# Rewriting the second half of a decoder kernel: engine orders, a padded norm sum, a folded layer norm and an in-place position mask

**Profiler page.** The page is one execution under the profiler, slowest core; times in us unless marked ns, Lnnn a source line. Parts: engine busy times, 40 slices in busy tenths (PEclk is TensorE's granted clock), DMA queues, the critical chain, the costliest instruction groups (busy, mean ns, idle before and its releaser), DMA issues.

```text
span 575.4 us, 9204 instructions
## 1 busy us (share of the span) xinstructions
PE 543.5 (94%) x2668; PEld 417.6 (73%) x2668; DVE 460.0 (80%) x1152; ACT 270.9 (47%) x614; POOL 381.4 (66%) x488
## 2 busy tenths in 40 slices
PE   4799999999999999999998999999999999999863
PEld 3588888888888888888876788776666677677621
DVE  5877777776886577777766889999999999999871
ACT  5222222222263122222212468777777777778873
POOL 1666666655555476666656555888888788888665
PEclk9999999999999999999999999999999999999995
DMA  7610110115010101011000111222112222222011
GB/s 230 213 38 19 38 38 19 38 25 217 19 38 19 24 31 38 19 36 38 19 19 0 38 55 38 75 73 63 65 59 75 74 74 75 73 74 76 36 57 73
DMA packets 19597, 33.50 MB, mean 58 GB/s; under 512 B 3513, under 2 KB 3897, under 8 KB 19547
## 3 DMA queue, kind: packets, MB, share of 16 engines
q1 hardware_dynamic: 19547, 32.91, 18.3%
HBM read 24.51 MB, written 8.39 MB: 57 GB/s over the span
## 4 chain that ended last, share of the span: by engine, by line
PE 56%; DVE 25%; issue 9%; POOL 7%; ACT 1%; DVEq 1%; POOLq 1%; DMA 0%; SPq 0%; ACTq 0%
PE bank L879 47%; DVE den L830 4%; DVE bn L600 4%; DVE q_x L805 3%; POOL st L328 3%; PE bank L918 3%; DVE q_x L786 2%; PE bank L1053 2%; DVE F L820 2%; PE bank L1003 1%; DVE att L781 1%; DVE F L847 1%; DVE st L606 1%; DVE den L758 1%; DVE F L838 1%
## 5 line engine op out<-in xcount | busy, mean ns | idle before, releaser
L879 PE MATMUL bank<-wkh,R 128*128 128x512 f32 x384 | 131.2, 403 | 2.7 <-DVE R L594 1.4
L879 PE MATMUL bank<-wqh,R 128*128 128x512 f32 x384 | 132.8, 407 | 0.0
L326 POOL TENSOR_TENSOR st<-st,consts 128x1 f32<-128x1 f32 x96 | 19.6, 204 | 116.9 <-DVE st L610 116.9
L879 PE MATMUL bank<-R 128*128 128x512 f32 x384 | 94.0, 393 | 0.0
L335 POOL TENSOR_TENSOR F<-F 128x256 f32<-128x256 f32 x64 | 58.9, 920 | 50.7 <-DVE F L619 50.5
L879 PEld LDWEIGHTS bank<-wkh,R 128*128 128x128 f32 x384 | 72.9, 190 | 20.2 <-issue 1.9
L618 DVE TENSOR_TENSOR F<-bank,rope_s 128x512 f32<-128x512 f32 x64 | 44.1, 689 | 50.4 <-PE bank L879 50.4
L879 PEld LDWEIGHTS bank<-R 128*128 128x128 f32 x384 | 72.0, 188 | 16.8 <-issue 1.0
L879 PEld LDWEIGHTS bank<-wqh,R 128*128 128x128 f32 x384 | 72.4, 188 | 15.3
L879 PE MATMUL bank<-wkl,R 128*128 128x512 f32 x192 | 76.4, 398 | 0.0
L879 PE MATMUL bank<-wql,R 128*128 128x512 f32 x192 | 75.7, 394 | 0.0
(11 more groups left out here) (105 smaller groups left out, 1085.1 us busy)
## 6 DMA issues: line engine op xcount, KB each, us to landing
xin<-in_x SPq DMA_DIRECT2D x64, 256.0 KB, 2.7
out<-yo SPq DMA_DIRECT2D x32, 256.0 KB, 2.0
q_x<-in_wk SPq DMA_DIRECT2D x4, 256.0 KB, 3.6
q_x<-in_wq SPq DMA_DIRECT2D x4, 256.0 KB, 5.5
q_x<-in_rhs_T SPq DMA_DIRECT2D x1, 1024.0 KB, 5.5
q_x<-in_wa_T SPq DMA_DIRECT2D x1, 1024.0 KB, 7.8
wv_s<-in_wv SPq DMA_DIRECT2D x1, 1024.0 KB, 5.3
wo_s<-in_wo SPq DMA_DIRECT2D x1, 1024.0 KB, 7.8
```

The lines of the kernel that those rows point to most:

```text
L879: last = pe.matmul(ps, a(c), m(c), start=opens and c == 0 and k == 0, stop=closes and c == n - 1 and k == 2)
```

**Starting point.**

| | us |
|---|---|
| median of 3 runs | 579.21 (576.5 to 579.42) |
| profiled execution | 577.26 |
| its span | 575.4 |
| PE busy | 543.5 (94%) |
| DVE busy | 460.0 (80%) |
| POOL busy | 381.4 (66%) |
| ACT busy | 270.9 (47%) |

**Computes.**

```python
x = x + attn(layernorm(x), Wq, Wk, Wv, Wo)
x = x + xattn(ctx, layernorm(x), W_a, W_p, V_p)
x = x + ffn(layernorm(x), rhs)

# attn
q = relu(rope(split_heads(x @ Wq))); k = relu(rope(split_heads(x @ Wk))); v = split_heads(x @ Wv)
v_pad = pad(v, one more column of 1.0)
vk  = einsum('bhke,bhkd->bhed', v_pad, k)
num = einsum('bhed,bhld->bhle', vk, q)
out = (num[..., :-1] / (num[..., -1:] + 1e-6)) merged @ Wo

# xattn: c_t is layernorm(x), q the context
hid = tanh(c_t @ W_p.T)                       # 100 columns
p_t = Sq * sigmoid(hid @ V_p.T)
window = clip(int(p_t) - 2 + arange(4), 0, Sq - 1)
scores = einsum('btwq,cq,btc->btw', q[window], W_a, c_t)
a_t = softmax(scores) * exp(-(window - p_t)**2 / 2)
out = einsum('btw,btwq->btq', a_t, q[window])

# ffn: rows of lhs and columns of rhs are scaled by absmax/127, rounded to integers, multiplied
out = (q_lhs @ q_rhs) * lhs_scale * rhs_scale
```

**Modification.**

- On every engine `b_step` is split into named functions of one tile and called in a new order with new lags; small per-tile values get four slots in place of two.
- The head layout of q and k becomes 32 adjacent columns a head. The product of q and the key sums is written to 33 columns a head, the 33rd holding 1e-6 from one memset, so that the sum over 33 columns is the denominator; the separate addition of 1e-6 is gone. `prod` gets two buffers.
- The second norm is no longer applied to the rows. The mean is taken out of the weights (`key_sums` on TensorE and `center_keys` on VectorE, once, at the end of the first half), and the reciprocal deviation is applied as the scale of the tanh and of the exponential.
- The score columns of the weights are scaled by -2^-80. The two comparisons of the position mask are added straight to the scores in PSUM, two operations where there were three; the maximum becomes a minimum, and a small product makes the bias of the exponential.

```diff
+        prod_all = F[:, 2:5].rearrange("p a n -> p (a n)")[:, 0:2 * HEADS * (HD + 1)]\
+            .rearrange("p (s h n) -> p s h n", s=2, h=HEADS)
...
-                                   keys(psX), ACT.Copy).then_inc(s["g_out"], 1)
+                                   keys(psX), ACT.Copy, scale=-KEY_SCALE).then_inc(s["g_out"], 1)
...
 # GpSimd
+                pool.memset(prod_all[:, :, :, HD], 1e-6).then_inc(s["pad_set"], 1)
...
+            def b_step(i):
+                if has(i, 5):
+                    norm_scale(3, i - 5, 0, "y8_set", i - 5 - 3)
+                if has(i, -3):
+                    head_products(i + 3)
+                if has(i, 8):
+                    column_scales(i - 8)
+                if has(i, 8):
+                    output(i - 8)
+                if has(i, -2):
+                    normalise_q(i + 2)
+                if has(i, 1):
+                    norm_scale(2, i - 1, 0, "e_set", i - 1 - 3)
...
 # ScalarE
-                    norm(2, i - 2, slot, cn[:, slot, :], at(q_x, i - 2))
...
+            def hidden(t):
...
+                act.activation(hid, hid, ACT.Tanh, scale=st[:, 1, t % 4, 3:4]).then_inc(s["hid_set"], 1)
+            def score_scale(t):
...
+                act.activation(sm_[:, t % 4, 8:9], st[:, 1, t % 4, 3:4], ACT.Copy, scale=-1.0 / KEY_SCALE)\
+                    .then_inc(s["nr_set"], 1)
...
+                act.activation(expd, sco[:, t % 2, :], ACT.Exp, bias=sm_[:, t % 4, 7:8], scale=sm_[:, t % 4, 8:9],
+                               accum_out=sm_[:, t % 4, 5:6]).then_inc(s["e_set"], 1)
...
 # VectorE
-                    dve.tensor_scalar(den[:, 2, :].rearrange("p (c h n) -> p c h n", c=DC, h=2),
-                                      den_h.unsqueeze(2).broadcast_to([P, DC, 2, HG]), 1e-6, None, ALU.add)\
-                        .then_inc(s["den_e"], 1)
...
-                    dve.tensor_scalar(msk[:, slot, :], pos_s[:, 0, :], sm_[:, slot, 2:3], None, ALU.is_gt)\
...
-                    dve.scalar_tensor_tensor(mk2[:, slot, :], pos_s[:, 1, :], sm_[:, slot, 2:3], msk[:, slot, :],
-                                             ALU.is_le, ALU.add).then_inc(s["n_set"], 1)
...
-                    dve.scalar_tensor_tensor(sco[:, slot, :], mk2[:, slot, :], OUTSIDE, psS[:, PH:PH + CW],
-                                             ALU.mult, ALU.add).then_inc(s["s_set"], 1)
...
+                dve.tensor_reduce(den[:, 0, t % 2, :], prod_all[:, t % 2], AX_X, ALU.add).then_inc(s["den_g"], 1)
...
+                dve.scalar_tensor_tensor(raw, pos_s[:, 0, :], sm_[:, t % 4, 2:3], raw, ALU.is_gt, ALU.add)\
+                    .then_inc(s["n1_set"], 1)
...
+                dve.scalar_tensor_tensor(sco[:, t % 2, :], pos_s[:, 1, :], sm_[:, t % 4, 2:3], raw, ALU.is_le, ALU.add)\
+                    .then_inc(s["s_set"], 1)
...
+                dve.tensor_reduce(sm_[:, t % 4, 4:5], sco[:, t % 2, :], AX_X, ALU.min).then_inc(s["mx_set"], 1)
...
+                dve.tensor_scalar(sm_[:, t % 4, 7:8], sm_[:, t % 4, 4:5], st[:, 1, t % 4, 3:4], 1.0 / KEY_SCALE,
+                                  ALU.mult, ALU.mult).then_inc(s["nb_set"], 1)
...
+                if now == NT - 2:
+                    center_keys()
...
+            def center_keys():
+                dve.wait_ge(s["gc_mm"], B)
+                for n in range(B):
+                    dve.scalar_tensor_tensor(gw[:, n], psX[:, n * GW:(n + 1) * GW].unsqueeze(1).broadcast_to([P, DC, GW]),
+                                             -1.0 / D, gw[:, n], ALU.mult, ALU.add).then_inc(s["gc_set"], 1)
...
+            def b_step(i):
+                if has(i, 6):
+                    inverse_scale(i - 6)
+                if has(i, 5):
+                    norm_bias(3, i - 5, 0)
+                if has(i, -3) and i > -3:
+                    denominators(i + 3)
+                if has(i, 4):
+                    second_sum(i - 4)
+                if has(i, 2):
+                    above_window(i - 2)
+                if has(i, 3):
+                    attention(i - 3)
+                if has(i, 2):
+                    below_window(i - 2)
+                if has(i, 4):
+                    statistics(3, i - 4, "x2_set")
+                if has(i, 2):
+                    best_score(i - 2)
+                if has(i, 4):
+                    mean_variance(3, i - 4, "normed3")
+                if has(i, 0):
+                    first_sum(i)
+                if has(i, 2):
+                    exponent_bias(i - 2)
+                if has(i, 5):
+                    row_maximum(i - 5)
+                if has(i, -3) and i > -3:
+                    inverse_denominators(i + 3)
+                if has(i, -2):
+                    qT_lo(i + 2)
+                if has(i, 0):
+                    statistics(2, i, "x1_set")
+                if has(i, 5):
+                    quant_scale(i - 5)
+                if has(i, 2):
+                    inverse_sum(i - 2)
...
                 if has(i, 1):
+                    hidden_sum(i - 1)
+                if has(i, 0):
+                    mean_variance(2, i, "e_set")
...
 # TensorE
+                if now == NT - 2:
+                    key_sums()
...
+            def key_sums():
...
+                for n in range(B):
+                    for c in range(DC):
+                        last = pe.matmul(psX[:, n * GW:(n + 1) * GW], ones[:, :], gw[:, n, c, :],
+                                         start=c == 0, stop=c == DC - 1)
+                    last.then_inc(s["gc_mm"], 1)
...
+            def b_step(i):
+                if has(i, 7):
+                    integer_transposes(i - 7)
+                if has(i, 4):
+                    context_product(i - 4)
+                if has(i, 0):
+                    attention_product(i)
...
+                if has(i, 7):
+                    last_product(i - 7)
                 if has(i, 3):
+                    att_transpose(i - 3)
+                if has(i, -2):
+                    qn_transposes(i + 2)
+                if has(i, 1):
+                    score_product(i - 1)
+                if has(i, 0):
+                    x1_transposes(i)
...
-    pairs = np.arange(D).reshape(D // P, HG, HD // 2, 2).transpose(0, 3, 1, 2).reshape(-1)
+    pairs = np.arange(D).reshape(HEADS, HD // 2, 2).transpose(0, 2, 1).reshape(-1)
```

More of the change, by code:

```diff
@@ L197, in f32, with run @@
             return ap.bitcast(F32)
[L199 to L215, removed]
-            middle()
[L218 to L229, removed]
+        def run(a_step, middle, b_step, first, last):
+            for i in range(-A_AHEAD, NT + 1):
+                a_step(max(i, 0) // T, i, i % 2)
+            middle()
+            for i in range(first, NT + last):
+                b_step(i)
         def has(i, lag):
-            return not isinstance(i, int) or 0 <= i - lag < NT
+            return 0 <= i - lag < NT
         def batch(bb, t):
             return t // T if isinstance(t, int) else bb
-        A_AHEAD, A_FIRST, A_SEAM = 2, 2, 4
+        A_AHEAD = 2
         def loaded(eng, sems, t, slot):
@@ L285, in a_step, with load_b, store @@
                     load(vp_s[:, :], v_p.broadcast_to([P, PH]), "vp")
-            def middle():
-                for t in range(2):
+            def load_b(t):
+                if t < 2:
                     sp.wait_ge(s["normed1"], NT - 1 + t)
[L291 to L306, removed]
+                else:
+                    sp.wait_ge(s["x1_set"], t - 1)
+                load_x(t, t % 2, xin, xb_in)
+            def store(t):
+                sp.wait_ge(s["out_set"], t + 1)
+                sp.dma_start(out_t[t], yo[:, t % 2, :]).then_inc(stored[t % 2], 16)
+            def b_step(i):
+                if has(i, -2):
+                    load_b(i + 2)
+                if has(i, 8):
+                    store(i - 8)
+            run(a_step, lambda: None, b_step, -2, 8)
             for n in range(2):
@@ new lines, in column_scales, with output @@
+            def column_scales(t):
+                pool.wait_ge(s["y8_set"], t + 1)
+                if t >= 1:
+                    pool.wait_ge(s["out_set"], t)
+                pool.tensor_tensor(y9, y8, rsb[:, :], ALU.mult).then_inc(s["y9_set"], 1)
+            def output(t):
+                pool.wait_ge(s["y9_set"], t + 1)
+                if t >= 2:
+                    pool.wait_ge(stored[t % 2], 16 * (t // 2))
+                pool.tensor_tensor(yo[:, t % 2, :], q_x[:, t, :], y9, ALU.add).then_inc(s["out_set"], 1)
@@ L395, in _ @@
+            run(a_step, middle, b_step, -3, 8)
         @block.scalar
@@ new lines, in qT_hi, with x1T_out @@
+            def qT_hi(t):
+                act.wait_ge(s["P1_done"], t + 1)
+                if t >= 2:
+                    act.wait_ge(s["P2_done"], t - 1)
+                split_hi(qTh[:, t % 2, :], psQT[:, :], "qTh_set")
+            def x1T_out(t):
+                act.wait_ge(s["P3_done"], t + 1)
+                if t >= 2:
+                    act.wait_ge(s["P4_done"], t - 1)
```

(239 more changed lines are left out.)

367 lines of the change are left out of this document (98 added, 269 removed).

**Predicted.** VectorE set the second half's period; after the change TensorE would be the limit. 579.2 - 11 (TensorE idle) + 2.6 (key sums) - 1.5 (filling and draining) = 569 us, range 560 to 577 us.

**Outcome.** The kernel now needs 2.2% less time.

| | before | after |
|---|---|---|
| median | 578.42 us (4 runs, 576.5 to 579.42) | 565.1 us (4 runs, 564.1 to 565.79) |
| ratio after/before | | 0.9777, 95% interval 0.9758 to 0.9795 |
| profiled execution, its span | 577.26, 575.4 us | 565.79, 564.0 us |
| one tile in the steady part of the second half | 7.54 us | 7.04 us |

A forecast was written before the change was run, and what follows sets the result against it.

The forecast's parts named there:

- VectorE set the period and TensorE was just behind: Second half, 7.54 us a tile: in a 40 us stretch VectorE is busy 39.08 us and TensorE 39.07 us.
- The epsilon addition costs 1098 ns for only 32 elements: Second half, each tile: this addition leaves VectorE, as does one of three mask operations.
- The fall of VectorE to about 6.2 us a tile: Second half: without the epsilon addition and one mask operation, VectorE falls by about 1.3 us a tile.
- TensorE's floor, forecast at about 7.2 us: Second half: TensorE keeps all its work and becomes the limit; only about 0.35 us of idle a tile can go.
- the term of 11 us: Second half: gain from TensorE's idle time, 0.35 us a tile x 32 tiles.
- The column sums of the keys: End of the first stage, where TensorE is full: 8 float32 products add about 2.6 us.
- Filling and draining: Ends of the second half's pipeline: still eight steps long, given 1 to 2 us less.
- The strongest way to the other side: Second half: a product waits 0.4 us a tile for an operation placed too late, 584 us; slower by over 0.5%: 0.12.

The follow-up runs named there:

- both stalls gone in the old order: Kernel before with the epsilon addition as a reduction over pairs and the first mask comparison written to PSUM, operations in the old order: 569.37 us, ratio 0.9854.

**Why the prediction was right, and where its steps were off.**

**VectorE set the period and TensorE was just behind: right.** Before, VectorE was busy 39.08 of 40 us in the steady second half and a tile took 7.54 us. With two stalls taken off VectorE, in the old order of all engines and with every operation kept, a tile took 7.03 us and TensorE was busy 40.00 of 40 us. The full change gives 7.04 us. So the main cause of the measured 13.3 us is that VectorE no longer stalls: 9.6 us of the 11.4 by which the profiled spans differ fall between tiles 8 and 27, where TensorE now runs without a gap.

**"The epsilon addition costs 1098 ns for only 32 elements": the number was right, its nature was not said.** It is 0.15 to 0.18 us of work and about 1 us of waiting for the GpSimd operation that runs at that moment. The same tensor_scalar on 16 contiguous elements took 1086 ns; a reduction that adds the same epsilon at the same place took 0.15 us. The Trainium skill states this in SBUF — State Buffer, section "Who interferes with whom": GpSimd and VectorE share one pair of SBUF ports, which a tensor_scalar in a two-port mode needs, and so does an operation with two SBUF inputs while GpSimd reads SBUF, and whichever comes second waits for the whole instruction; an operation with at most one SBUF input outside those modes doesn't. The runs agree on each kind: tensor_scalar 1.1 us, scalar_tensor_tensor with two SBUF inputs 1.1 us, the same with one input in PSUM 0.28 us, tensor_reduce 0.15 us, all against a GpSimd product of 1.3 us that reads and writes SBUF. In which mode a tensor_scalar ran, no run shows.

**What that changes in the sum.** The prediction took 1.1 us off VectorE for the addition as if it were work. With the addition alone gone, the kernel took 572.8 us and a tile 7.33 us, because the second mask operation, with two SBUF inputs, met the same GpSimd product and grew from 0.28 to 0.95 us on average. The full change escapes this; its two mask operations, with one operand in PSUM, take 0.30 and 0.29 us:

```profile
L850 DVE SCALAR_TENSOR_TENSOR bank<-pos_s,sm_,bank 128x81 f32<-128x81 f32 x20 | 6.0, 300 | 0.0
...
L858 DVE SCALAR_TENSOR_TENSOR F<-pos_s,sm_,bank 128x81 f32<-128x81 f32 x20 | 5.8, 291 | 0.0
```

In the new order they also meet other GpSimd operations than before; with the stalls gone in the old order the operand in PSUM was enough, and in the full change the two were not separated. The fall of VectorE to about 6.2 us a tile, which came out at 34.10/40 x 7.04 = 6.0 us, needed both the addition and the mask. Both stalls gone, without any new order, the kernel took 569.4 us against 578.0, 8.6 of the 13.3 us; by the profiled spans it is 9.7 of 11.4.

**TensorE's floor, forecast at about 7.2 us: mis-sized.** It measured 7.04. The hidden idle time had been read as 0.35 us a tile from one visible gap and one overlap; it was 0.50. The gain was then multiplied by 32 tiles, and only 19 intervals ran at the long period; tiles 5 to 8 took 7.03 us already in the kernel before (359.12 to 380.22 us for three), and TensorE was busy 40.00 of 40 us from 340 to 380 us. So the term of 11 us was 9.6 us by the trace: one factor too small, the other too large. That the two partly cancel is luck.

**The column sums of the keys, forecast at 2.6 us more: right.** TensorE's list in the kernel after shows them start at 293.95 us and the next product at 296.30, 2.35 us.

**Filling and draining, forecast at 1 to 2 us less: right in sign, the term that was furthest off.** Outside the tiles 8 to 27 the two spans still differ by 1.8 us, although the kernel after carries the 2.35 us of key sums there and lay 1.58 us behind from its stretch at the lower clock. So filling, draining and the turn between the halves gained 5.8 us. By the medians it is about 6 us (578.4 - 9.6 + 2.35 - 565.1). A wait of 1.66 us in front of the key sum of the second batch, at 311.96 us in the kernel before, is 0.18 us after; with both stalls gone in the old order it was 1.60. From the last score product to the end of the span the kernel after needs 25.70 us, the one before 27.92. The stretches, kernel before, kernel after, both stalls gone in the old order, and only the mask comparison in PSUM in the old order (length, busy PE, PEld, DVE, ACT, POOL, granted clock, DMA):

```profile
547.48:575.40 27.92, 14.10 (x56) 5.73 (x56) 11.55 (x38) 14.46 (x31) 18.02 (x20) 0.70 0.17 64
...
538.30:564.00 25.70, 14.31 (x65) 6.22 (x64) 11.90 (x42) 16.57 (x37) 20.49 (x23) 0.80 0.22 82
...
537.50:565.70 28.20, 14.69 (x56) 6.03 (x56) 11.33 (x38) 14.44 (x31) 18.03 (x20) 0.69 0.17 65
...
546.10:573.00 26.90, 12.21 (x56) 5.38 (x56) 11.48 (x38) 14.90 (x31) 18.04 (x20) 0.80 0.18 68
```

So of the 2.2 us about 1 goes with the granted clock, which was not the same in the two executions, and 1.2 us remain at an equal 0.80. The other 2 us, in filling and in the last tiles, were not traced further. What is left comes with the new order or the dropped normalisation and not from the stalls; which of the two was not isolated. The gain in the steady tiles was forecast 1.4 us too high and the gain at the ends more than 4 us too low; that the two errors partly cancel, so that 569 us stands near the measured 565.1, is luck.

The median with both stalls gone in the old order, 569.4 us, leaves 4.3 us to the kernel after. The profiled spans, 565.7 and 564.0 us, differ by only 1.7 us. Two of the four executions behind that median took 570.5 us at a mean granted clock of 0.977, against 0.985 in the profiled one and 0.987 to 0.991 in those of the kernel after. No trace of such an execution was kept, so how much of the 4.3 us belongs to the new order stays open.

**The strongest way to the other side, new orders that make a product wait 0.4 us a tile: did not come.** The new order leaves VectorE 1 us a tile of room. With the epsilon addition put back into it, as a tensor_scalar that waited 0.4 us of its 0.6, the kernel took 565.3 us against 565.1.

**What to carry to other kernels.**

A small VectorE operation whose time is far over its size, and whose end falls on the end of a GpSimd operation, is probably a wait; compare the same line in a stretch where GpSimd is idle. Take away every operation of that kind behind it too, by a PSUM operand, a reduction or another place, or the wait only moves to the next one. When two engines are nearly full, count only the tiles that run at the long period, and take the second engine's floor from the starts of its instructions. Compare kernels by the starts of the same product, stretch by stretch: by the medians the mask comparison in PSUM alone was worth 3.0 us, by the traces 1.3 us in the tiles and 1.0 us in a last stretch with a higher granted clock.

**What the runs showed of the hardware that was not expected.**

- A VectorE wait for GpSimd is counted as busy time of VectorE with no releaser; VectorE's 39.08 us of 40 before held some 5 us of it (about 1 us for each of 5.3 tiles).
- A tensor_scalar on 128x1 did not wait: L824 took 0.14 us at 445.87, inside GpSimd's product from 445.84 to 447.14, while the one on 128x32 behind it waited to the end.
- The comparison that opens the mask took 0.30 us on average when it wrote to PSUM and 0.36 when it wrote to SBUF; with PSUM it also ended in 0.30 us inside a GpSimd product (467.67 us, product from 467.46 to 468.75).
- In six kernels with the old order the stretch behind the last score product took 28.2, 27.9, 27.5, 27.5, 27.0 and 26.9 us, at a mean granted clock of 0.69, 0.70, 0.71, 0.71, 0.78 and 0.80.
